# Norm stages worked row tile by row tile, two norms in a row folded into one, and expert weights moved in pairs

### What does this kernel compute?

```python
def _layernorm(x, eps=1e-05):
    m, v = mean(x), var(x)
    return (x - m) / sqrt(v + eps)

# block 2 (groups g = 0..3), z = LN(LN(x)) * ln_g + ln_b
#   moe_g = sum over top-2 experts of iw * (relu(z @ W1 + b1) @ W2 + b2)
#   out  += gw[g] * (LN(z + moe_g) * gln_g[g] + gln_b[g])
# block 3, x = LN(x2):
#   h  = segment_mean(x[src], dst) @ W1l.T + b1l + x @ W1r.T
#   h  = relu(LN(h) * ln1_w + ln1_b) + x
#   h2 = segment_mean(h[src], dst) @ W2l.T + b2l + h @ W2r.T
#   x  = x2 + LN(h2) * ln2_w + ln2_b + h
# block 4, x = LN(x3), h = LN(x) * ln_g + ln_b:
#   top 2 of h @ w_r.T + b_r, gates = softmax
#   mixed = sum of gates * (gelu(h @ W1 + b1) @ W2 + b2)
#   return x3 + x + mixed
```

### Which lines change?

- Groups 2 and 3, the row norm behind them, both convolution norms and the norm ahead of the router are worked row tile by row tile: each tile has its own moments, root (`root`, one ScalarE instruction a tile) and scaling, staggered by one or two tiles.
- In `conv` TensorE transposes tile j and then makes the root product of tile j - 1, instead of five transposes and then five root products.
- The norm of a norm is one scaling by 1 / sqrt(v (1 + eps) + eps^2) (`root_of_two`). The inner norm's addition into X is made later, behind the slot computation, as a scaling and shift of X.
- The first half of the logits waits for three transposed tiles only.
- ScalarE makes the high parts of weight units 15 and 17 later in its program. The low parts of the first four expert weight units are made by VectorE behind the slot computation instead of by GpSimd ahead of it.
- Expert weights come in transfers of 1 MB (two units) instead of 512 KB; a pair is asked for when both of its units' low parts are made.

The diff, without the names of semaphores and constants:

```diff
...
@@ -255,12 +257,13 @@
         weight_hi, weight_lo = sem("weight_hi"), sem("weight_lo")
-        item_raw = [sem(f"item_raw_landed{i}") for i in range(DEEP)]
+        item_raw = [sem(f"item_raw_landed{i}") for i in range(DEEP // 2)]
         item_hi, even_lo, odd_lo = sem("item_weight_hi"), sem("item_even_weight_lo"), sem("item_odd_weight_lo")
         work_full, work_drained = sem("work_full"), sem("work_drained")
         acc_full, acc_drained = sem("acc_full"), sem("acc_drained")
         iotas, step = sem("iotas_made"), sem("vector_step")
         ln_std, ln_mom, ln_out, ln_coef = sem("ln_std"), sem("ln_moments"), sem("ln_out"), sem("ln_coefficients")
+        tile_mom, tile_std = sem("tile_moments"), sem("tile_std")
         xt_hi, y_hi, y_lo = sem("xt_hi"), sem("y_hi"), sem("y_lo")
@@ -335,16 +338,23 @@
             rows_load(0, 12, 6, rows_in_s[2])
-            for k in range(RING):
-                sp.wait_ge(weight_lo, STATIC - RING + k + 1)
-                sp.dma_start(raw_slot(k), wmoe[0, k]).then_inc(item_raw[k], 16)
+            def raw_pair(k):
+                n = k % DEEP
+                if n < RING:
+                    return raw[:, n:n + 2, :]
+                return (HB if n < RING + 2 else U)[:, 0:4, :].rearrange("p (k a) n -> p k (a n)", k=2)
+            for k in range(0, RING, 2):
+                sp.wait_ge(weight_lo, STATIC - RING + k + 2)
+                sp.dma_start(raw_pair(k), wmoe[0, k:k + 2].rearrange("k p n -> p k n")).then_inc(item_raw[k // 2], 16)
             sp.wait_ge(rows_free, 3)
             rows_load(0, 18, 2, rows_in_s[3])
             sp.wait_ge(items_ready, 1)
-            for k in range(RING, DEEP):
+            for k in range(RING, DEEP, 2):
                 if k == RING + 2:
                     sp.wait_ge(acc_full, ACC["FB"] + NT)
-                sp.dma_start(raw_slot(k), wmoe[0, k]).then_inc(item_raw[k], 16)
+                sp.dma_start(raw_pair(k), wmoe[0, k:k + 2].rearrange("k p n -> p k n")).then_inc(item_raw[k // 2], 16)
@@ -355,12 +365,14 @@
                 after = sp.value_load(items[0:1, bass.ds(i + 1, 1)], min_val=0, max_val=NX - 1)
-                for m in range(PER_ITEM):
+                for m in range(0, PER_ITEM, 2):
                     k = m + DEEP
-                    sp.wait_ge((even_lo, odd_lo)[m % 2], i * 8 + (m // 2 + 1))
-                    sp.dma_start(raw_slot(k),
-                                 wmoe[bass.ds(here if k < PER_ITEM else after, 1), k % PER_ITEM]
-                                 .rearrange("a p n -> (a p) n")).then_inc(item_raw[k % DEEP], 16)
+                    sp.wait_ge(even_lo, i * 8 + (m // 2 + 1))
+                    sp.wait_ge(odd_lo, i * 8 + (m // 2 + 1))
+                    sp.dma_start(raw_pair(k),
+                                 wmoe[bass.ds(here if k < PER_ITEM else after, 1),
+                                      k % PER_ITEM:k % PER_ITEM + 2]
+                                 .rearrange("a k p n -> (a p) k n")).then_inc(item_raw[k % DEEP // 2], 16)
                     if m == DEEP:
@@ -404,15 +416,14 @@
                 lo(n % RING, wsp[:, n % RING, 0, :], wsp[:, n % RING, 1, :])
-            pool.wait_ge(xs_src, 3 * NT)
-            for k in range(RING):
-                item_lo(0, k)
             pool.wait_ge(slots_ready, 1)
             pool.wait_ge(xg_blank, 16)
             for c in range(2):
                 for j in range(NT):
                     pool.indirect_dma_start(xg_rows, bass.IndirectOffsetOnAxis(ap=slot[:, j, c:c + 1], axis=0),
                                             Z[0:TP, j, :], None).then_inc(xg_sent, 16)
+            pool.wait_ge(even_lo, RING // 2)
+            pool.wait_ge(odd_lo, RING // 2)
             for k in range(RING, DEEP):
@@ -455,13 +466,28 @@
-                act.wait_ge(item_raw[k % DEEP], i * 32 + 16 * (k // DEEP + 1))
+                act.wait_ge(item_raw[k % DEEP // 2], i * 32 + 16 * (k // DEEP + 1))
                 copy(split_slot(k, 0), raw_slot(k), item_hi)
             def norm(name):
                 act.wait_ge(ln_mom, LN[name] + 1)
                 act.activation(std[:, :], mv[:, :, 1], ACT.Sqrt, bias=epst[:, 0:1]).then_inc(ln_std, 1)
+            roots = [0]
+            def root(j):
+                roots[0] += 1
+                act.wait_ge(tile_mom, roots[0])
+                act.activation(std[:, j:j + 1], mv[:, j, 1:2], ACT.Sqrt, bias=epst[:, 0:1]).then_inc(tile_std, 1)
+            def root_of_two(j):
+                roots[0] += 1
+                act.wait_ge(tile_mom, roots[0])
+                act.activation(std2[:, j:j + 1], mv[:, j, 1:2], ACT.Sqrt, bias=eps2[:, 0:1], scale=1.0 + EPS)
+                act.activation(std[:, j:j + 1], mv[:, j, 1:2], ACT.Sqrt, bias=epst[:, 0:1]).then_inc(tile_std, 1)
             def norm_apply(n, src, dst):
@@ -469,11 +495,15 @@
+            def turned(name, j):
+                k = WORK[name] + j
+                act.wait_ge(work_full, k + 1)
+                copy(XT[:, 0, :, TP * j:TP * j + TP], blocks(k), xt_hi)
             def transposed(name):
-                k = WORK[name]
-                for j in range(NT):
-                    act.wait_ge(work_full, k + j + 1)
-                    copy(XT[:, 0, :, TP * j:TP * j + TP], blocks(k + j), xt_hi)
+                for j in range(NT):
+                    turned(name, j)
@@ -592,32 +622,41 @@
             hi_unit(13)
-            norm("g2")
+            for j in range(NT):
+                root(j)
             hi_unit(14)
-            norm("g3")
-            hi_unit(15)
-            norm("x2")
-            transposed("T3")
+            for j in range(NT):
+                root(j)
+                if j >= 1:
+                    root(j - 1)
+            turned("T3", 0)
+            root(NT - 1)
+            for j in range(1, NT):
+                turned("T3", j)
             act.wait_ge(acc_full, ACC["C1"])
             for j in range(NT):
                 act.wait_ge(xs_src, j + 1)
                 copy(XS[:, 0, j, :], U[0:TP, j, :], xs_hi)
                 copy(AT[:, 0, j, :], tot[:, j, :], at_hi)
+            hi_unit(15)
             aggregated("AG1")
             hi_unit(16)
-            hi_unit(17)
-            norm("c1")
+            for j in range(NT):
+                root(j)
             transposed("T4")
             split_rows(1)
+            hi_unit(17)
             aggregated("AG2")
-            norm("c2")
-            act.wait_ge(acc_full, ACC["C2"] + NT)
+            for j in range(NT):
+                root(j)
+                if j >= 1:
+                    root_of_two(j - 1)
+            turned("T5", 0)
+            root_of_two(NT - 1)
+            for j in range(1, NT):
+                turned("T5", j)
             for k in range(RING):
                 hi_item(0, k)
-            norm("x3")
-            norm_apply(4, X, U)
-            norm("w0")
-            transposed("T5")
             act.wait_ge(u_free, 2)
@@ -708,10 +747,12 @@
-            def logits(name, c0, n):
+            def logits(name, c0, n, drained=(0, 0)):
                 assert w[0] == WORK[name]
-                for t0, tw in HALF:
+                for (t0, tw), behind in zip(HALF, drained):
+                    if behind:
+                        pe.wait_ge(work_drained, behind)
                     three(work()[0:n, 0:tw],
@@ -848,16 +889,34 @@
-            transpose("T3", U, ln_out, NT * LN_OUT["x2"])
-            def conv(s, k):
-                weights(k)
-                pe.wait_ge(work_drained, w[0])
-                banks = [acc(j)[0:TP, :] for j in range(NT)]
-                for j in range(NT):
+            def conv(s, k, name, ready, before):
+                assert w[0] == WORK[name]
+                banks = []
+                def turn(j):
+                    pe.wait_ge(ready, before + j + 1)
+                    b = work()
+                    for dk in range(KD):
+                        last = pe.transpose(b[:, TP * dk:TP * dk + TP],
+                                            U[0:TP, j, 128 * dk:128 * dk + 128], ident[0:TP, 0:TP])
+                    last.then_inc(work_full, 1)
+                def root_term(j):
+                    if j == 0:
+                        weights(k)
+                    pe.wait_ge(work_drained, WORK[name] + j + 1)
+                    banks.append(acc(j)[0:TP, :])
                     three(banks[j], [(XT[:, 0, kc, TP * j:TP * j + TP], XT[:, 1, kc, TP * j:TP * j + TP],
                                       wpart(k, kc, 0), wpart(k, kc, 1)) for kc in range(KD)], True, False)
+                for j in range(NT):
+                    turn(j)
+                    if j >= 1:
+                        root_term(j - 1)
+                root_term(NT - 1)
                 if s == 0:
@@ -881,13 +940,11 @@
-            conv(0, 14)
-            transpose("T4", U, xs_src, NT)
-            conv(1, 16)
+            conv(0, 14, "T3", ln_out, NT * LN_OUT["x2"])
+            conv(1, 16, "T4", xs_src, NT)
```

(184 more changed lines are left out.)

### Where does the old version spend its time?

How to read it: one execution, slowest core, us unless ns; L and a number is a source line. 1 busy time by engine, 2 the same in 40 slices (tenths; PEclk the granted TensorE clock), 3 DMA queues, 4 the chain that set the end, 5 groups by cost and what they waited for, 6 DMA issues and landing times.

```text
span 1106.1 us, 16924 instructions
## 1 busy us (share of the span) xinstructions
PE 908.5 (82%) x5505; PEld 793.3 (72%) x5506; DVE 713.4 (64%) x1316; ACT 444.9 (40%) x753; POOL 328.6 (30%) x159
## 2 busy tenths in 40 slices
PE   3998999989579989469497252999999999999970
PEld 2776978878468876358386222998899999989960
DVE  7886967765867774964745860674375685545582
ACT  3232836542323331132212211575375675555660
POOL 4143001000003461401100244454154454444454
PEclk9998999999688997779799565799599999999995
DMA  7122001000874321210200037475466676656644
GB/s 246 63 76 76 1 1 38 1 1 1 334 267 141 96 75 46 65 69 19 77 1 1 0 84 257 168 272 191 152 233 221 217 272 217 211 186 225 194 167 139
DMA packets 48650, 141.02 MB, mean 127 GB/s; under 512 B 7769, under 2 KB 8150, under 8 KB 48350
## 3 DMA queue, kind: packets, MB, share of 16 engines
q1 hardware_dynamic: 38354, 125.17, 33.1%
q10 hardware_dynamic: 5772, 10.12, 2.8%
q0 software_dynamic: 4480, 5.14, 1.8%
HBM read 118.65 MB, written 21.75 MB: 127 GB/s over the span
## 4 chain that ended last, share of the span: by engine, by line
PE 65%; DVE 13%; issue 9%; POOL 6%; DMA 3%; ACT 2%; DVEq 1%; ACTq 0%; POOLq 0%; SPq 0%
PE bank L684 53%; PE bank L780 7%; DVE stats L989 2%; POOL BIG L395 2%; POOL wsp L395 2%; PE bank L702 1%; DVE HB L1406 1%; DVE Z L1034 1%; DMA U<-in_wmoe 1%; POOL BIG L428 1%; DMA BIG<-og_rows,slot 1%; PE bank L911 1%; PE bank L846 1%; DVE Z L1038 1%; DVE X L1496 1%
## 5 line engine op out<-in xcount | busy, mean ns | idle before, releaser
L684 PE MATMUL bank<-BIG 128*128 128x512 f32 (+5 forms) x1443 | 247.8, 332 | 0.0
L684 PEld LDWEIGHTS bank<-BIG 128*128 128x128 f32 (+2 forms) x1443 | 219.0, 193 | 24.2
L391 POOL TENSOR_TENSOR wsp<-raw,wsp 128x1024 fp32r<-128x1024 f32 x36 | 91.1, 2548 | 429.6 <-ACT wsp L443 429.6
L395 POOL TENSOR_TENSOR wsp<-raw,wsp 128x1024 fp32r<-128x1024 f32 x40 | 96.5, 2416 | 218.6 <-ACT wsp L443 130.2
L684 PE MATMUL bank<-wsp,BIG 128*125 128x512 f32 (+1 forms) x612 | 156.1, 406 | 4.5 <-DVE BIG L982 3.4
L684 PEld LDWEIGHTS bank<-BIG,wsp 128*128 128x128 f32 x1080 | 142.7, 208 | 10.0 <-issue 8.0
L684 PE MATMUL bank<-BIG,wsp 128*128 128x256 f32 (+1 forms) x1080 | 142.9, 296 | 7.2 <-issue 7.2
L684 PEld LDWEIGHTS bank<-wsp,BIG 128*125 128x125 f32 (+1 forms) x612 | 115.0, 192 | 33.0 <-issue 5.3
L443 ACT ACTIVATE wsp<-raw 128x1024 fp32r<-128x1024 f32 x112 | 115.2, 1056 | 54.5 <-PE bank L684 51.7
L684 PE MATMUL bank<-wsp,XT 128*125 128x512 f32 x480 | 116.9, 406 | 4.9 <-issue 3.0
L684 PEld LDWEIGHTS bank<-wsp,XT 128*125 128x125 f32 x480 | 91.6, 192 | 29.4 <-issue 4.2
(11 more groups left out here) (208 smaller groups left out, 1079.2 us busy)
## 6 DMA issues: line engine op xcount, KB each, us to landing
raw<-in_wmoe SPq DMA_DIRECT2D x76, 512.0 KB, 4.4
HB<-in_wmoe SPq DMA_DIRECT2D x38, 512.0 KB, 4.4
U<-in_wmoe SPq DMA_DIRECT2D x38, 512.0 KB, 4.4
raw<-in_wstat SPq DMA_DIRECT2D x36, 512.0 KB, 3.5
xg_rows<-BIG SPq DMA_DIRECT2D x1, 6656.0 KB, 23.2
og_rows<-BIG SPq DMA_DIRECT2D x1, 6144.0 KB, 39.1
Z<-xg_rows SPq DMA_DIRECT2D x10, 512.0 KB, 4.3
BIG<-gate_rows ACTq DMA_DIRECT2D x32, 156.5 KB, 3.2
```

The lines of the kernel that those rows point to most:

```text
L391: pool.tensor_tensor(low, raw[:, slot, :], hi.bitcast(F32), ALU.subtract).then_inc(weight_lo, 1)
L395: pool.tensor_tensor(split_slot(k, 1), raw_slot(k), split_slot(k, 0).bitcast(F32), ALU.subtract).then_inc((even_lo, odd_lo)[k % 2], 1)
L684: last = pe.matmul(o_, l, r, start=start and n == 0 and m == 0, stop=stop and n == len(terms) - 1 and m == 2)
```

### How long did it take before?

| what | us |
|---|---|
| median of 3 runs (1100.09 to 1106.61) | 1101.07 |
| the profiled execution's own time | 1107.99 |
| its span in the trace | 1106.1 |
| TensorE busy (matmul) | 908.5 (82%) |
| VectorE busy | 713.4 (64%) |
| ScalarE busy | 444.9 (40%) |
| GpSimd busy | 328.6 (30%) |

### Did it help?

The kernel now needs 2.5% less time.

The changed kernel took 1076.51 us (median of four runs, 1072.37 to 1079.42) against 1103.77 us for the kernel before on the same chip: ratio 0.9748, 95% interval 0.9711 to 0.9785, or 27.3 us less. Its profiled execution took 1079.26 us with a span of 1077.4 us.

What follows compares the result with a forecast made beforehand. Where the change acts, VectorE was taken to set the order while TensorE waits. Savings near 10, 11 and 13 us gave 1101 - 34 = 1067 us; with three us held back, 1070 us, range 1054 to 1086.

Steps and rivals of the forecast that it cites:

- The norm stages ahead of the router: Behind the second convolution: tile work starts one bank after the product begins, two norm rounds become one; near 13 us saved.
- The addition of 8 us that held the logits: Ahead of the router: the 8.02 us addition moves into the time in which scattered rows travel, part of the 13 us.
- Groups 2 and 3 and the row norm: Ahead of the first convolution: group 2's tail fills waits between product banks, root products start early; near 10 us saved.
- The first convolution's norm: Behind the first convolution's products: tail falls from 15 to about 9 us, products start 3 us before it ends; near 11 us.
- Root products started early by interleaving: In both convolutions: root products start about 5 us before the last row tile is ready, and 3 us before the tail ends.
- VectorE's 11 us of work behind the slots: Behind the slots: four low weight halves and rescaling X, about 11 us more, hidden since item rows arrive some 20 us later.
- Pairs of 1 MB neither help nor hurt: Item loop: pairs asked for one unit later change nothing, TensorE waiting 2.5 us in 380 us; late pairs could cost 45 us.
- Three us held back for TensorE's slow clock: After scattered work: an allowance of three us for TensorE's slow clock, raising the forecast from 1067 to 1070 us.

### Why was the prediction right in its sum and wrong in several of its steps?

The main cause of the gain is the one that was forecast: VectorE's chain of norm passes between two products of TensorE became shorter, and most of all ahead of the router. With only the expert transfers put back to 512 KB, the changed kernel took 1085.02 us against 1107.63 us before (ratio 0.9809, 0.976 to 0.9858), so the norm stages and what belongs to them are worth some 22.6 us of the 27.3 us. The traces give 21.7 us for them: 24.1 us at the first item's rows (678.55 against 654.46 us), less 2.4 us by which the changed kernel's trace was ahead before the first edit. The other part, about 8 us when measured alone (1092.56 us, ratio 0.9925, interval 0.9883 to 0.9966), comes from the pairs of weight units, for which the prediction had nothing. The two measured shares, each from a comparison of its own, add up to 31 us and the whole to 27; the changed kernel's own runs lie 7 us apart, and the clock in the first and third item moves them by as much (over the traces the first item took 43.9 to 48.6 us, the third 38.8 to 53.0 us).

**The norm stages ahead of the router (13 us forecast).** Right. From the second convolution's last products to the copy of the logits the kernel before took 52.66 us and the changed one 40.18 us: 12.5 us. With that stage alone put back the trace had 52.65 us again. With only the rescaling of X and the four low parts put back ahead it had 48.15 us, so 8.0 of the 12.5 us belong to these two; the other 4.5 us belong to the row-tile work and the folded norm, which no run took apart.

**The addition of 8 us that held the logits.** Right in the size, with a cause that the prediction left out here: GpSimd. A rival reckoning was that TensorE's logits products, 4.7 us, run beside it and leave only 3 us. With the rescaling of X ahead of the copy, and GpSimd making weight low parts as before, the stage took 48.15 us, 8.0 us more: five rescalings took 10.5 us instead of 3.1 us. GpSimd's four low parts lay beside them with a mean of 2.49 us each, and each VectorE pass took 2.16 us, nearly as long as the GpSimd instruction beside it. The Trainium skill, page "SBUF — State Buffer", section "SBUF: two separate sides", says that VectorE, in a two-port mode or with two inputs in SBUF, and GpSimd share a pair of ports under an exclusive lock, which one of them holds for a whole instruction while the other is blocked. By that rule, such a VectorE pass that finds GpSimd at work waits for the end of its instruction; the trace agrees (2.16 beside 2.49 us). Whether moving the low parts alone would have won as much is not shown: undisturbed, the five passes take 3.1 us and would fit beside the logits' products of 4.7 us. The totals do not show these 8 us either: that kernel's ratio to the kernel before was 0.9748, as the changed kernel's.

**Groups 2 and 3 and the row norm (10 us forecast).** Right in mechanism, but 5.9 us: the first aggregation came 8.3 us earlier (500.80 against 492.51 us), and 2.4 us of that stood there before group 2's products (422.41 against 419.97 us), ahead of every edit. The first root product did start 4.8 us before the last row tile was ready (469.26 and 474.06 us), as forecast. It followed a wait of 4.7 us, at a granted clock of 0.50, and took 5.15 us where the later ones took 2.8 us; behind the last one the degree product waited 2.5 us for VectorE's low parts of the rows and edge counts, which had run beside the root products before. GpSimd's low parts still met VectorE once: a small step of 2.18 us (0.16 us alone) and a pass of 2.90 us, at 442 us.

**The first convolution's norm (11 us forecast).** Wrong: 4.3 us. The prediction moved the root products earlier and forgot what had been hidden under them. Its two named terms, a tail 6 us shorter and products 3 us before its end, add up to 9 us and not 11. Counted from the end of the first convolution's last products (534.03 and 525.66 us), the first root product came 19.5 us later before and 8.0 us later after, so 11.5 us were won: the tail of row tiles was 5.0 us shorter (10.3 instead of 15.3 us), the first product came 2.3 us before its end, and before it had come 4.3 us behind it, after the transposes. Of these, 2.0 us went back in the root products (17.6 instead of 15.6 us), which now have three transposes of 0.43 us between them and of which the first took 5.2 instead of 4.5 us at the low clock; and 5.3 us in the aggregation, which took 22.8 instead of 17.5 us. In the kernel before, the ten additions into X ran from 556.4 to 562.6 us, beside the root products. In the changed kernel they begin at 550.2 us, about when the aggregation does (551.3 us), and five of them meet the low parts of unit 17, made by GpSimd later than before. VectorE's groups of instructions, 545 to 570 us before, and 545 to 562 us after:

```profile
L1475 DVE TENSOR_TENSOR X<-X,U 125x512 f32<-125x512 f32 x5 | 3.1, 685 | 0.0
```

```profile
L1601 DVE TENSOR_TENSOR X<-X,U 125x512 f32<-125x512 f32 x5 | 7.5, 1562 | 0.0
L1601 DVE TENSOR_TENSOR X<-X,rows 125x512 f32<-125x512 f32 x5 | 3.1, 687 | 0.0
```

The first drain of an aggregation bank so came at 560.9 us, and TensorE stood for want of a bank. With the additions spread between the drains, the stage took 58.5 us instead of 64.25 us, which gives the 5.7 us back and makes the stage's gain about 10 us, near the forecast 11.

**Root products started early by interleaving (5 and 3 us forecast, within the two stages above).** The products did start 4.8 and 2.3 us early; that this is a gain was wrong. With five transposes and then five root products, T3 lost next to nothing (degree product at 489.13 against 489.34 us) and T4 was 3.2 us shorter (61.0 against 64.25 us). Interleaving starts the products earlier, but it also spaces the last transposes 3.2 us apart, and VectorE, whose splits and additions stand behind the last low part, is idle 2.5 to 3.3 us before each of the last ones. VectorE in the changed kernel, T4:

```profile
540.19 0.68 DVE L1039 TENSOR_TENSOR XT<-bank,XT 128x500 fp32r<-128x500 f32 x1 [3.34 <-ACT XT L454]
543.41 0.68 DVE L1039 TENSOR_TENSOR XT<-bank,XT 128x500 fp32r<-128x500 f32 x1 [2.53 <-ACT XT L454]
546.63 0.68 DVE L1039 TENSOR_TENSOR XT<-bank,XT 128x500 fp32r<-128x500 f32 x1 [2.54 <-ACT XT L454]
```

Another order held the first root product back: ScalarE makes the high part of the first transposed tile only behind the root of the fifth tile. The tile was transposed by 526.5 us, its high part came at 530.88 us and its low part at 532.90 us, and TensorE waited 7.2 us; no run changed that. ScalarE in the changed kernel:

```profile
530.67 0.29 ACT L482 ACTIVATE std<-mv,epst 125x1 f32<-125x1 f32 x1 [3.60 <-DVE mv L1066]
530.88 1.04 ACT L454 ACTIVATE XT<-bank 128x500 fp32r<-128x500 f32 x2
```

So the gain of these stages does not come from interleaved products. What is left is the tile-wise passes of VectorE that fill the gaps between product banks; that is read from the traces, as no run put these two stages back into batches.

**VectorE's 11 us of work behind the slots, which was to show nothing.** Nearly right: it cost 1.0 us. The ten scatters on GpSimd took 18.8 us (626.87 to 645.66) instead of 14.8 us (651.96 to 666.79), one of them 4.67 us while VectorE made the four low parts. From the last scatter to the first item's transposes it then took 8.8 us instead of 11.8 us, so 3.0 of the 4.0 us came back; why, no run shows. (The rows came 27 us behind the slots in the kernel before, not some 20.) The long scatter:

```profile
630.05 4.67 POOL L423 DMA_INDIRECT xg_rows<-Z,slot  x1 [0.30 <-issue]
```

**Pairs of 1 MB neither help nor hurt.** Wrong. They gave about 8 us. The prediction looked at the waits of the loop, 2.5 us in all, and took them for their own price. The one wait stands between the second and the third item, where TensorE changes from 128x512 to 128x128 products. Right at its end the granted clock fell from 1.00 to 0.50 (2.4 to 1.2 GHz), and it stayed low from 776 to 802 us, though TensorE was busy all that time: the third item took 53.0 us and, with the clock at 1.00, 38.99 us. With 512 KB the wait was 2.55 and 2.16 us and the item 53.0 and 52.75 us; with pairs the wait was 0.99 to 1.4 us, and the item 38.8 to 39.1 us in four profiled executions out of six, 45.2 us in the changed kernel's own (wait 0.99 us) and 50.3 us in that with X rescaled ahead (1.33 us). So among the kernels with pairs the length of the wait does not tell which one keeps its clock, and that a shorter wait keeps it is the likely reading of eight traces, not shown. What shortens the wait is not settled either. With 512 KB the trace names no releaser for it and with pairs it names a GpSimd low part, for which the first product of an item has no wait in the program; a fetch of the code of the one-tile body, held up by weight transfers, would fit. The packets of the traces fit it too: a transfer of 16 KB on an instruction queue begins 1.1 to 1.2 us before the first product of the third item in both kernels with 512 KB (774.76 us with the product at 775.92 us, and 751.03 with 752.09 us), and 0.1 to 0.5 us behind that product in all six with pairs. But no run here took it apart.

**Three us held back for TensorE's slow clock.** In the profiled execution the first item took 4.7 us more than before (48.6 against 43.9 us) at a mean granted clock of 0.64 instead of 0.71; in four variants of the changed kernel it was 0.2 to 1.4 us more, in a fifth 4.6 us. So a term of this kind was there, and its size changed from trace to trace.

That the sum came out inside the range (34 us less 3 forecast, 27.3 measured) is thus partly luck: 7 us too much in the first convolution's stage and 4 us in that of the groups, against some 8 us of the pairs that were not foreseen.

### What carries over to other kernels?

When a stage is moved earlier, list what ran hidden beside it, in the order of the engine that does it: ten additions that cost nothing beside root products cost 5.7 us as soon as the products went ahead. Price a short wait of TensorE with the clock that follows it, and not by its length: behind one of 2.5 us the same products took 14 us longer here. Interleave two chains on one engine only when no third engine waits for the end of the first.

### What did the runs show of the hardware that was not expected?

- A wait of 2.2 to 2.6 us of TensorE between two items was followed by a granted clock of 0.50 for some 27 us in both traces that had it, though TensorE was busy all that time. Of six traces with a wait of 0.99 to 1.4 us, four kept 1.00; in the one of 0.99 us the clock fell for some 14 us (mean 0.85 over the item instead of 0.74), in one of 1.33 us for some 24 us.
- A rescaling pass of VectorE with one large input, 0.6 us alone, took 2.16 us on average beside four GpSimd low parts. Additions with two large inputs, 0.62 us alone, averaged 1.56 us where GpSimd made two low parts for a part of the time.
- A scatter on GpSimd, 1.19 us alone, took 4.67 us while VectorE made four low parts of weights (4.61 us in all).
- One transfer of 1 MB landed after 4.8 to 4.9 us (median) where one of 512 KB took 4.4 us, so a pair comes hardly later than a single one. The Trainium skill, page "DMA: Bandwidth & Descriptors", section "Bandwidth", advises transfers of 1 MiB or more for a good share of the peak rate; the trace agrees in direction.
